# Softmax of a graph attention layer: exponentials head by head on ScalarE, with bias and accumulated sums

### What does this kernel compute?

```python
enc = relu(edge_attr @ edge_W.T + edge_b).reshape(-1, H, D)
alpha = einsum('ehd,hd->eh', h_src, a_src) + einsum('ehd,hd->eh', h_dst, a_dst)
alpha = alpha + sum(enc * h_dst, axis=-1)
alpha = where(alpha >= 0, alpha, 0.2 * alpha)
amax = segment_max(alpha, dst)
ex = exp(alpha - amax[dst])
denom = segment_sum(ex, dst)
out = segment_sum(h_src * (ex / maximum(denom[dst], 1e-10))[..., None], dst)
```

### What does the change do?

VectorE no longer subtracts the maximum from the 288 scores; it writes the negated maximum of 8 heads into a new tile, `ntop`. ScalarE takes eight exponentials per tile, each of 36 slots of one head (read and written with a stride of 8 elements), with that head's column of `ntop` as bias and that head's sum as accumulated output. VectorE's sum of the probabilities is gone, its chain has seven steps instead of eight, and a wait for the finished output of the tile before stands ahead of the clamp.

```diff
+            ntop = sb("ntop", [P, HEADS], ctx=ed)
...
-                            act.activation(pr[:, 0:CAP * HEADS], al[:, b, 0:CAP * HEADS], ACT.Exp).then_inc(exp_ready, 1)
+                            for h in range(HEADS):
+                                ins = act.activation(pr3[:, 0:CAP, h], al4[:, b, 0:CAP, h], ACT.Exp, bias=ntop[:, h:h + 1],
+                                                     accum_out=lsave[:, bass.ds(t, 1), h])
+                            ins.then_inc(exp_ready, 1)
...
-                        ch = Chain(v, c_soft, 8)
+                        ch = Chain(v, c_soft, 7)
...
-                            v.tensor_tensor(a3, a3, bc(top, 1, CAP), ALU.subtract).then_inc(al_ready, 1)
+                            v.tensor_scalar(ntop[:], top, -1.0, None, ALU.mult).then_inc(al_ready, 1)
...
-                            ch.step(v.tensor_reduce(total, pr3[:, 0:CAP, :].rearrange("p s h -> p h s"), AX.X, ALU.add))
                             weigh(b, 1, before)
...
                             ch.wait()
+                            after(v, oo_ready, t)
                             ch.run(v.tensor_scalar(rl[:], total, 1e-10, None, ALU.max))
```

### What does the profiler show before the change?

The page is one execution under the profiler, slowest core; times in us unless marked ns, Lnnn a source line. Parts: engine busy times, 40 slices in busy tenths (PEclk is TensorE's granted clock), DMA queues, the critical chain, the costliest instruction groups (busy, mean ns, idle before and its releaser), DMA issues. The chain is left out here.

```text
span 2477.2 us, 34341 instructions
## 1 busy us (share of the span) xinstructions
PE 2047.6 (83%) x8646; PEld 1522.6 (61%) x8704; DVE 1489.0 (60%) x3029; ACT 592.2 (24%) x1504; POOL 1265.1 (51%) x1251
## 2 busy tenths in 40 slices
PE   5988688888888888877776666739999999999995
PEld 3666355555555655544554455538878788888784
DVE  8862789989899998879888666732112112222111
ACT  2643122222221111111111033313222222222221
POOL 5144677777777777777777437742222122222221
PEclk7989688888888888888888877759999999999997
DMA  8454455455555555545444246632332332232224
GB/s 276 170 171 156 127 149 140 137 142 143 145 144 141 137 142 140 138 135 138 137 134 126 72 144 198 196 118 39 69 68 35 69 69 34 39 69 39 65 35 125
DMA packets 170259, 294.00 MB, mean 119 GB/s; under 512 B 30330, under 2 KB 128740, under 8 KB 169380
## 3 DMA queue, kind: packets, MB, share of 16 engines
q0 software_dynamic: 71312, 179.36, 28.8%
q1 hardware_dynamic: 83468, 87.27, 11.3%
q10 hardware_dynamic: 15368, 26.22, 3.2%
HBM read 217.79 MB, written 81.35 MB: 121 GB/s over the span
## 5 line engine op out<-in xcount | busy, mean ns | idle before, releaser
L820 POOL DMA_INDIRECT hbuf<-table,recb x847 | 807.4, 953 | 272.9 <-issue 263.1
L1509 POOL DMA_INDIRECT acc<-yo,id_now x104 | 161.6, 1554 | 642.5 <-DVE yo L1782 615.2
L884 PE MATMUL psum<-msg,ident 128*128 128x256 f32 x1840 | 440.2, 390 | 41.4 <-DVE msg L1070 41.1
L884 PEld LDWEIGHTS psum<-msg,ident 128*128 128x128 f32 x1840 | 360.5, 198 | 129.9 <-DVE msg L1070 63.9
L1572 PE MATMUL psum<-f_xT,fw 128*128 128x256 f32 x1664 | 387.0, 392 | 29.2 <-issue 18.6
L1572 PEld LDWEIGHTS psum<-f_xT,fw 128*128 128x128 f32 x1664 | 326.9, 197 | 82.2 <-issue 21.8
L1582 PE MATMUL psum<-fw,hT 128*128 128x256 f32 x1664 | 367.8, 379 | 0.0
L1623 ACT ACTIVATE hT<-psum,fb 128x256 f32<-128x256 f32 x416 | 194.9, 473 | 604.6 <-PE psum L1572 558.3
L1582 PEld LDWEIGHTS psum<-fw,hT 128*128 128x128 f32 x1664 | 312.1, 190 | 40.3
L1059 DVE SCALAR_TENSOR_TENSOR prod<-psum,hd 128x1024 f32<-128x1024 f32 x230 | 280.7, 1220 | 34.9 <-PE psum L875 28.9
L1062 DVE TENSOR_REDUCE al<-prod 128x32 f32<-128x1024 f32 x230 | 280.7, 1220 | 7.9
(11 more groups left out here) (311 smaller groups left out, 2330.4 us busy)
## 6 DMA issues: line engine op xcount, KB each, us to landing
xr<-xs SPq DMA_DIRECT2D x53, 260.0 KB, 2.7
hbuf<-table,recb POOLq DMA_INDIRECT x847
fw<-in_w ACTq DMA_DIRECT2D x12, 1024.0 KB, 7.2
table<-tab SPq DMA_DIRECT2D x49, 136.0 KB, 2.5
hd<-hperm ACTq DMA_DIRECT2D x49, 136.0 KB, 2.7
recs<-rec ACTq DMA_DIRECT2D x3, 2216.0 KB, 8.2
xnd<-xn SPq DMA_DIRECT2D x49, 128.0 KB, 2.2
xrow<-xnd SPq DMA_DIRECT2D x49, 128.0 KB
```

The source lines that it names most:

```text
L820: pool.indirect_dma_start(hbuf[:, b, s, :], None, table, bass.IndirectOffsetOnAxis(ap=rec_i[:, b, s, REC // 2 - 1:REC // 2], axis=0)).then ...
L884: mm = pe.matmul(AC[:, 0:C], ident[:], msg[:, k % MR, s, :], start=(k == 0 and s == 0), stop=False, skip_group_check=True)
L1509: pool.indirect_dma_start(acc, bass.IndirectOffsetOnAxis(ap=id_now[:, r:r + 1], axis=0), yo[:, r, :], None, compute_op=ALU.add).then_inc(s ...
```

### How fast was the old version?

| what | value |
|---|---|
| time, median of 3 runs | 2476.56 us (2466.73 to 2476.99) |
| the profiled execution: its time, its span | 2478.91 us, 2477.2 us |
| granted TensorE clock, mean | 0.864 |
| busy over the span: PE, DVE, ACT, POOL | 83%, 60%, 24%, 51% |
| softmax tiles between 400 and 1400 us | 41 |
| subtraction of the maximum, L1093, DVE | 458 ns each |
| sum of the probabilities, L1103, DVE | 452 ns each |
| exponential, L1023, ACT | 419 ns each |
| clamp of 128x8 sums, L1108, DVE | 209 ns each |
| copy of 128x1, L989, ACT | 183 ns each |
| square of 128x256 with accumulated output, L1005, ACT | 383 ns each, and 194 ns for the accumulator's read |

### What was predicted before the run?

In the edge stage no engine had much to spare and POOL set the pace. A 1.9 us delay less TensorE's 1.0 left 0.9 a tile, partly hidden: 0.7 us times 49 tiles, 34 us, giving 2510 us, between 2474 and 2550.

### Faster or slower?

Slower: a run takes 1.9% more time than it did.

The changed kernel takes 2522.17 us (median of 8 runs, 2517.04 to 2524.14) against 2475.04 us for the kernel before on the same chips (8 runs): ratio 1.0191, 95% interval 1.0177 to 1.0206. It is 47 us slower.

A forecast was written before the change was run, and what follows sets the result against it.

The forecast's parts named there:

- VectorE's two passes are worth 0.7 us a tile and buy little: Edge stage, VectorE: passes of 0.46 and 0.45 us go, a 0.2 us negation comes; little gain, as POOL sets the pace.
- Eight exponentials take about 2.8 us instead of 0.42: ScalarE, each tile: 36-column activations of about 0.2 us plus 0.19 us accumulator reads overlapping by about 0.1; 2.4 to 3.1 us.
- xTe, and the projections and encodings behind it, come 1.9 us later: ScalarE's copy of xTe follows exponentials ending near 823.1, so TensorE's projections and next encodings come 1.9 us later.
- TensorE has 1.0 us of waiting for messages to give in each tile: TensorE's loop in the edge stage: 40.5 us of waiting for messages, 1.0 us a tile, absorbs delay and leaves 0.9.
- The first weighing has to wait as well: VectorE's first weighing, at 821.75 before, waits until 823.1; VectorE has 1.5 us plus the 0.7 saved to give.
- Some tiles, paced by gathers, hide it: Edge stage: tiles paced by POOL's gathers hide the 0.9 us left; 0.7 us times 49 tiles is taken, 34 us.

### Why was the prediction right about the direction and short of the size?

The main cause: the eight exponentials delay the copy of `xTe`, which stands behind them on ScalarE; TensorE's projections wait for that copy, and everything behind them on TensorE, the encodings that VectorE needs next above all, comes late. The first 32 tiles lost 1.74 us each by it, 55.7 us in all; the next 15, in which gathered rows set the pace, lost nothing. With that delay alone put into the kernel before (seven exponentials of constants ahead of the copy, VectorE's passes kept, the probabilities on time) the kernel took 2520.7 us, as the changed one (2522.17) did, and its loss lay in the same 32 tiles (722.5 us against 671.1 before). With the copy moved ahead of the exponentials in the changed kernel it took 2481.0 us, although VectorE then waited longer for the probabilities (77.8 us over 48 tiles instead of 53.6).

Point by point:

- *VectorE's two passes are worth 0.7 us a tile and buy little, since POOL sets the pace and VectorE already waits for it.* Right in the outcome; the reason held in the last tiles alone, as VectorE's wait for gathered rows between the first tile's output and the 48th's was 2.6 us in the first 32 tiles and 58.8 in the next 15. With VectorE's two passes gone and one exponential as before (without the bias and the sums) the kernel took 2471.9 us, ratio 1.0006 (0.9985 to 1.0027), as VectorE only waited longer for gathered rows (81.8 us against 61.4) and for encodings (34.6 against 24.5).
- *Eight exponentials take about 2.8 us instead of 0.42.* Right in the sum, 2.74 us, and wrong in its parts, whose errors offset each other. A 36-column activation was put at 0.2 us and took 0.311; each step came to 0.34 us because the read of the accumulator, 0.188 us, overlaps both its neighbours. By the page "ScalarE: Activation LUTs" of the Trainium skill (section "What ACT_TABLE_LOAD costs") an activation whose bias is a column in memory takes about 280 ns plus 0.833 ns per column, and one with constants 186 ns plus the same. As estimates from these figures that is 310 ns for 36 columns with the bias and 426 ns for 288 without, so that the bias would be the missing tenth. The traces agree: 311 ns with the bias, and 419 ns for the exponential of before. No run here left out the bias alone.
- *xTe, and the projections and encodings behind it, come 1.9 us later, and TensorE has 1.0 us of waiting for messages to give in each tile, which leaves 0.9.* The delay is right: in the first 32 tiles TensorE's wait for `xTe` grew from 14.8 to 77.1 us, 1.95 us a tile. The 1.0 us is the step that failed. It is a mean over a stretch in which the waiting was not spread evenly: of 41.1 us before, 33.7 lay in the 15 tiles paced by gathers, and the first 32 had 7.4 us, 0.23 us a tile. So these tiles had almost nothing to give, and they took 1.74 us longer each (55.7 us together), not 0.9.
- *The first weighing has to wait as well.* It does, 53.6 us over the tiles, and this cost nothing of its own: with other work of VectorE put ahead of that wait it shrank to 2.3 us, and the kernel still took 2520.8 us.
- *Some tiles, paced by gathers, hide part of it, which leaves 0.7 us a tile, 34 us.* Right in kind, and too small where it applied: in the 15 tiles from the 33rd output on, the whole delay was hidden. POOL's gathers, those of rows and of indices together, came one every 1.27 us there in both kernels (346 in 439.0 us before, 338 in 427.6 us after), and VectorE's wait for their rows fell from 58.8 to 28.6 us. The stretch even became 11.4 us shorter, as eight more gathers (533 against 525) had been done in the first one.

So the way was right, and that 34 us came as near to 47 as it did is partly luck: the loss was put too low in the first 32 tiles and too high in the next 15, and the two errors work against each other.

What is left when `xTe` comes first, 0.34% (0.14 to 0.54), was not taken apart. Whether that order would help the kernel before was not tried.

### What carries over to other kernels?

Before work goes from a busy engine to an idle one, look at what stands behind it in the idle engine's own order: ScalarE was busy a quarter of the time, and yet 2.3 us more on it stopped TensorE, since the next instruction in its queue was what TensorE waited for. Where the long piece can stand behind that instruction, put it there; here this gave 41 of the 47 us back. An engine's saving is worth something only where its own time sets the pace: here 0.7 us a tile less work on VectorE gave nothing (ratio 1.0006), as it spent what it saved waiting. And before slack is subtracted from a delay, see in which tiles it lies: a mean of 1.0 us a tile was 0.23 us in the tiles that needed it.

### What did the runs show of the hardware?

Cutting an instruction into eight is dear where each is short: 0.42 us for 288 columns became 2.74 us for eight times 36. Most of a short activation does not depend on its columns (a copy of one column took 0.183 us before, the exponential of 288 columns 0.419), and each accumulated output adds an instruction of its own of 0.188 us.

The projections became slower where TensorE had waited longer ahead of them. Between 280 and 1450 us a 128x512 matmul of theirs took 1,049 ns before, 1,085 ns after the change, and 946 ns with `xTe` first, behind waits for `xTe` of 67.8, 140.9 and 22.2 us. In the tile of the kernel after that is shown above the granted clock was 0.68 in the stretch with the wait, 0.50 (1.2 GHz) during the projections and 1.00 (2.4 GHz) later in the tile. During the projections of one tile it was 0.50 in the kernel before as well, and 0.52 with `xTe` first, so a single tile does not show the difference; over the first 32 tiles the granted clock was 0.83 before, 0.80 after and 0.88 with `xTe` first. The windows of the kernel after (us from:to, length, busy us of PE, PEld, DVE, ACT and POOL with their counts, granted clock, DMA share, GB/s):

```profile
833.00:839.50 6.50, 2.55 (x14) 1.19 (x15) 4.46 (x9) 4.29 (x20) 4.83 (x6) 0.68 0.59 159
839.50:845.10 5.60, 5.56 (x6) 1.82 (x7) 5.41 (x7) 0.81 (x2) 4.23 (x5) 0.50 0.44 122
849.00:855.00 6.00, 6.00 (x29) 4.77 (x28) 5.65 (x6) 0.00 (x0) 3.87 (x5) 1.00 0.47 133
```

The projections of the changed kernel were busy 10.6 us longer between 280 and 1450 us than those of the kernel before (272.0 us against 261.4, both of their lines together), which is about a fifth of the loss if all of it lies on TensorE's path. No run changed the clock alone.
